# A second layer norm's scale and shift moved from VectorE to ScalarE and GpSimd, with reordered attention queues

**Profiler page.** How to read it: one execution, slowest core, us unless ns; L and a number is a source line. 1 busy time by engine, 2 the same in 40 slices (tenths; PEclk the granted TensorE clock), 3 DMA queues, 4 the chain that set the end, 5 groups by cost and what they waited for, 6 DMA issues and landing times.

```text
span 263.5 us, 10876 instructions
## 1 busy us (share of the span) xinstructions
PE 220.8 (84%) x4167; PEld 172.3 (65%) x4167; DVE 195.1 (74%) x715; ACT 171.1 (65%) x365; POOL 120.4 (46%) x145
## 2 busy tenths in 40 slices
PE   0851799899999979999989983949999999999960
PEld 0531467656567556565665652639999999999950
DVE  2996338889899898898979999667789645545440
ACT  4269459689496893894966920236777687777710
POOL 7829900040460730814606408107657754545560
PEclk9997579999999999999999996598999999999996
DMA  6998000000030020110200201267837555545300
GB/s 180 301 371 235 2 1 5 2 2 5 16 113 5 33 94 6 62 66 26 101 6 33 94 5 61 80 180 202 278 111 265 159 155 135 142 127 145 99 4 0
DMA packets 17456, 25.75 MB, mean 98 GB/s; under 512 B 2747, under 2 KB 13117, under 8 KB 17410
## 3 DMA queue, kind: packets, MB, share of 16 engines
q1 hardware_dynamic: 13616, 16.12, 21.5%
q0 software_dynamic: 3360, 8.73, 9.3%
q10 hardware_dynamic: 434, 0.27, 0.5%
HBM read 14.78 MB, written 10.78 MB: 97 GB/s over the span
## 4 chain that ended last, share of the span: by engine, by line
PE 47%; DVE 25%; issue 11%; ACT 7%; SPq 3%; DMA 2%; POOLq 1%; POOL 1%; DVEq 0%
PE bank L1408 10%; PE bank L1417 9%; PE bank L1242 8%; DVE probs L747 6%; PE bank L1183 4%; ACT h_t L480 3%; DVE z_t L721 3%; PE bank L1295 2%; PE bank L1175 2%; PE bank L1280 2%; PE bank L1271 2%; DVE k_t L714 2%; SPq L253 2%; ACT exp_q L491 2%; ACT relu_q L486 2%
## 5 line engine op out<-in xcount | busy, mean ns | idle before, releaser
L440 POOL DMA_INDIRECT out_dram<-q_m,slot_token x39 | 39.7, 1018 | 27.0 <-DVE q_m L993 17.5
L393 POOL TENSOR_TENSOR guess<-var,minus_half 128x4 f32<-128x4 f32 x8 | 8.3, 1038 | 91.2 <-DVE var L803 91.2
L747 DVE TENSOR_TENSOR probs<-bank,causal 128x512 f32<-128x512 f32 x64 | 42.3, 682 | 7.7 <-PE bank L1242 7.6
L1242 PE MATMUL bank<-q_m,k_t 64*64 64x256 f32 x512 | 37.8, 414 | 6.7 <-issue 4.5
L1408 PE MATMUL bank<-q_m 128*128 128x128 f32 x312 | 42.7, 281 | 0.3 <-ACT q_m L581 0.3
L508 ACT ACTIVATE q_m<-q_t,slot_head 128x512 f32<-128x512 f32 x64 | 41.4, 711 | 0.2
L1417 PE MATMUL bank<-q_m,v_m 128*128 128x128 f32 x312 | 41.2, 275 | 0.0
L1408 PEld LDWEIGHTS bank<-q_m 128*128 128x128 f32 x312 | 39.4, 198 | 0.6 <-issue 0.6
L1417 PEld LDWEIGHTS bank<-q_m,v_m 128*128 128x128 f32 x312 | 38.0, 192 | 0.0
L410 POOL DMA_INDIRECT sorted_rows<-row_buf,slot_i x32 | 32.7, 1021 | 8.7 <-issue 7.2
L976 DVE COPY q_m<-w_all 128x512 f32 x39 | 17.2, 444 | 21.0 <-PE bank L1417 18.7
(11 more groups left out here) (211 smaller groups left out, 410.6 us busy)
## 6 DMA issues: line engine op xcount, KB each, us to landing
v_m<-sorted_rows SPq DMA_DIRECT2D x23, 196.0 KB, 2.4
x_all<-in_L_attn_x_dram SPq DMA_DIRECT2D x16, 128.0 KB, 4.3
w_all<-in_L_ffn_W_dram SPq DMA_DIRECT2D x1, 2048.0 KB, 9.6
probs<-sorted_rows SPq DMA_DIRECT2D x10, 196.0 KB, 2.8
sorted_rows<-zeros SPq DMA_DIRECT2D x8, 196.0 KB
q_m<-sorted_rows SPq DMA_DIRECT2D x6, 196.0 KB, 2.4
out_dram<-q_m,slot_token POOLq DMA_INDIRECT x39, 2.3
sorted_rows<-row_buf,slot_i POOLq DMA_INDIRECT x32
```

The lines of the kernel that those rows point to most:

```text
L440: pool.indirect_dma_start(out_rows, bass.IndirectOffsetOnAxis(ap=slot_token[ring][:], axis=0), y_row[ring], None, bounds_check=B * T - 1, ...
L747: V.tensor_tensor(probs[:, s, b, part], score_bank[part][:].rearrange("p (n t) -> p n t", n=2), causal[:].rearrange("p a t -> p (a t)").un ...
L1242: last = mm(score_bank[part][L * half:L * half + L, 4 * L * n:4 * L * n + 4 * L], k_t[par][rows, tok:tok + L], q_m[par][rows, 4 * half:4 * ...
```

**Timings so far.**

- time, median of 3 runs: 265.89 us (265.43 to 267.24)
- profiled execution: its time, its span: 265.3 us, 263.5 us
- TensorE busy: 220.8 us, 84%
- VectorE busy: 195.1 us, 74%
- ScalarE busy: 171.1 us, 65%
- GpSimd busy: 120.4 us, 46%
- chain that ended last: TensorE, VectorE, issue, ScalarE: 47%, 25%, 11%, 7%

**Reference program.**

```python
mod = (silu(c) @ wmod).reshape(2, 6, 1, 128)
sa, ca, ga, sb, cb, gb = mod[:, 0], ..., mod[:, 5]      # ga, gb are kept away from 0
h = layernorm(x) * (1 + ca) + sa                        # first norm
x = x + ga * linear_attention(h)                        # elu(q)+1, elu(k)+1, 16 heads of 8
h = layernorm(x) * (1 + cb) + sb                        # second norm: what the change moves
e = argmax(h @ Wg + bg)                                 # expert of each token
x = x + gb * (gelu(h @ W1[e]) @ W2[e])
```

**Change tried.** For all groups but the last, GpSimd writes the centred and scaled rows to a new tile `plain`. TensorE turns those rows, and ScalarE applies 1 + cb and sb, which are per-partition columns in that layout, as it takes the turned rows out of PSUM, in one pass for each batch element. For the rows that are scattered, GpSimd does the multiplication and the addition, between its scatters; VectorE does neither. Two columns more are made at the start. The queues of VectorE and TensorE in the attention steps are written in another order.

```diff
...
@@ -102,6 +102,8 @@
         c_bc = sb("c_bc", [P, B, P])
         sa_col = sb("sa_col", [P, B])
         ca1_col = sb("ca1_col", [P, B])
+        ss_col = sb("ss_col", [P, B])
+        cs1_col = sb("cs1_col", [P, B])
         mod_bc = sb("mod_bc", [P, B, 4, C])
         gate_a = sb("gate_a", [P, B, 2, C])
         gate_s = sb("gate_s", [P, B, 2, C])
@@ -129,6 +131,7 @@
         mean2, diff2, var2, guess2, newton2, rstd2 = (
             sb(n, [P, GT]) for n in ("mean2", "diff2", "var2", "guess2", "newton2", "rstd2"))
         xhat = sb("xhat", [P, GT, C])
+        plain = sb("plain", [P, GT, C])
         h_t = sb("h_t", [P, GT * P])
         relu_q = sb("relu_q", [P, GT * P])
         relu_k = sb("relu_k", [P, GT * P])
@@ -393,20 +396,29 @@
                 nc.gpsimd.tensor_tensor(guess2[:], var2[:], minus_half[:], ALU.pow).then_inc(guess2_ready, 1)
 
             def route_centre(r):
-                x1, h2 = row_buf[r % 2][:, :, C:2 * C], row_buf[r % 2][:, :, 0:C]
                 pool.wait_ge(norm2_ready, r + 1)
-                nc.gpsimd.tensor_tensor(h2, x1, mean2[:].unsqueeze(2).broadcast_to([P, GT, C]), ALU.subtract
+                wait_ge(pool, h2t_mm, r)
+                nc.gpsimd.tensor_tensor(plain[:], row_buf[r % 2][:, :, C:2 * C],
+                                        mean2[:].unsqueeze(2).broadcast_to([P, GT, C]), ALU.subtract
                                         ).then_inc(centred, 1)
 
             def route_scale(r):
-                h2 = row_buf[r % 2][:, :, 0:C]
                 pool.wait_ge(centred, r + 1)
-                nc.gpsimd.tensor_tensor(h2, h2, rstd2[:].unsqueeze(2).broadcast_to([P, GT, C]), ALU.mult
+                nc.gpsimd.tensor_tensor(plain[:], plain[:], rstd2[:].unsqueeze(2).broadcast_to([P, GT, C]), ALU.mult
                                         ).then_inc(plain_ready, 1)
+
+            def route_modulate(r, part):
+
+                pool.wait_ge([plain_ready, scaled][part], r + 1)
+                h2 = row_buf[r % 2][:, :, 0:C].rearrange("p (b s) c -> p b s c", b=B)
+                nc.gpsimd.tensor_tensor(h2, h2 if part else plain[:].rearrange("p (b s) c -> p b s c", b=B),
+                                        mod_bc[:, :, 2 - part, :].unsqueeze(2).broadcast_to([P, B, 2, C]),
+                                        [ALU.mult, ALU.add][part]).then_inc([scaled, h2_ready][part], 1)
 
             def route_scatter(r, t):
                 pool.wait_ge(gate_rows, 2)
                 pool.wait_ge(slots_ready, r + 1)
+                pool.wait_ge(h2_ready, r + 1)
                 pool.indirect_dma_start(sorted_rows, bass.IndirectOffsetOnAxis(ap=slot_i[r % 2][:, t:t + 1], axis=0),
                                         row_buf[r % 2][:, t, :], None).then_inc(scattered[r % 2], 16)
 
@@ -422,7 +434,13 @@
                     route_scale(g - 1)
                 if placed:
                     route_scatter(g - 2, 1)
+                if route:
+                    route_modulate(g - 1, 0)
+                if placed:
                     route_scatter(g - 2, 2)
+                if route:
+                    route_modulate(g - 1, 1)
+                if placed:
                     route_scatter(g - 2, 3)
                 if core:
                     route_root(g)
@@ -537,7 +555,14 @@
 
             def route_turned(r):
                 act.wait_ge(h2t_mm, r + 1)
-                nc.scalar.activation(h2_t[:], F0[:], ACT.Copy).then_inc(h2t_ready, 1)
+                if r == G - 1:
+                    nc.scalar.activation(h2_t[:], F0[:], ACT.Copy).then_inc(h2t_ready, 1)
+                    return
+                for b in range(B):
+                    cols = slice(2 * P * b, 2 * P * b + 2 * P)
+                    last = nc.scalar.activation(h2_t[:, cols], F0[:, cols], ACT.Identity, bias=ss_col[:, b:b + 1],
+                                                scale=cs1_col[:, b:b + 1])
+                last.then_inc(h2t_ready, 1)
 
             def step(g):
 
@@ -680,6 +705,8 @@
             dve.wait_ge(cols_mm, 1)
             V.tensor_copy(sa_col[:], F1[:, 0:B])
             V.tensor_scalar(ca1_col[:], F1[:, B:2 * B], 1.0, None, ALU.add)
+            V.tensor_copy(ss_col[:], F1[:, 2 * B:3 * B])
+            V.tensor_scalar(cs1_col[:], F1[:, 3 * B:4 * B], 1.0, None, ALU.add)
             V.tensor_copy(bg_bc[:], F2[:, 0:E])
 
             dve.wait_ge(root_ready, 1)
@@ -827,15 +854,6 @@
                 h2 = row[:, :, 0:C].rearrange("p (b s) c -> p b s c", b=B)
                 chain.link(V.tensor_tensor(h2, h2, mod_bc[:, :, 2, :].unsqueeze(2).broadcast_to([P, B, 2, C]),
                                            ALU.mult))
-                V.tensor_tensor(h2, h2, mod_bc[:, :, 1, :].unsqueeze(2).broadcast_to([P, B, 2, C]),
-                                ALU.add).then_inc(h2_ready, 1)
-
-            def route_modulate(r):
-                dve.wait_ge(plain_ready, r + 1)
-                h2 = row_buf[r % 2][:, :, 0:C].rearrange("p (b s) c -> p b s c", b=B)
-                V.tensor_tensor(h2, h2, mod_bc[:, :, 2, :].unsqueeze(2).broadcast_to([P, B, 2, C]),
-                                ALU.mult).then_inc(scaled, 1)
-                dve.wait_ge(scaled, r + 1)
                 V.tensor_tensor(h2, h2, mod_bc[:, :, 1, :].unsqueeze(2).broadcast_to([P, B, 2, C]),
                                 ALU.add).then_inc(h2_ready, 1)
 
@@ -1012,8 +1030,6 @@
                 front = 0 <= g + 1 < G
                 route = 1 <= g < G
                 if core:
-                    core_state(g, 2)
-                    core_probs(g, 0, 1, 0)
                     core_probs(g, 0, 1, 1)
                 if route:
                     route_newton(g - 1, 1)
@@ -1027,21 +1043,20 @@
                     front_elu_q(g + 1)
                 if core:
                     core_probs(g, 1, 0, 0)
+                    core_probs(g, 1, 0, 1)
+                if front:
+                    front_elu_k(g + 1)
+                if core:
+                    core_state(g, 2)
+                if front:
+                    front_scan(g + 1, 0)
+                if core:
                     core_y(g, 0)
-                if front:
-                    front_elu_k(g + 1)
-                if core:
-                    core_probs(g, 1, 0, 1)
-                if route:
-                    route_modulate(g - 1)
-                if front:
-                    front_scan(g + 1, 0)
+                    core_probs(g, 1, 1, 0)
+                if front:
+                    front_scan(g + 1, 1)
                 if core:
                     core_state(g, 3)
-                if front:
-                    front_scan(g + 1, 1)
-                if core:
-                    core_probs(g, 1, 1, 0)
                     core_y(g, 1)
                     core_probs(g, 1, 1, 1)
                 if front:
@@ -1051,26 +1066,28 @@
                     route_argmax(g - 1, 2, F2)
                     route_argmax(g - 1, 3, F2)
                     route_argmax(g - 1, 4, F2)
+                if front:
+                    core_state(g + 1, 0)
+                if route:
                     route_argmax(g - 1, 5, F2)
                 if front:
                     front_den(g + 1, 0)
                 if route:
                     route_argmax(g - 1, 6, F2)
-                if front:
-                    core_state(g + 1, 0)
+                if core:
+                    core_y(g, 2)
+                if front:
                     front_den(g + 1, 1)
-                if core:
-                    core_y(g, 2)
+                if route:
+                    route_slots(g - 1, 1, F2)
+                if core:
                     core_y(g, 3)
                 if route:
-                    route_slots(g - 1, 1, F2)
+                    route_slots(g - 1, 2, F2)
                 if front:
                     front_den(g + 1, 2)
                 if route:
-                    route_slots(g - 1, 2, F2)
-                if front:
-                    core_probs(g + 1, 0, 0, 0)
-                    core_probs(g + 1, 0, 0, 1)
+                    route_slots(g - 1, 3, F2)
                 if g == -1:
                     dve.wait_ge(root_ready, 2)
                     first_rstd(TAIL)
@@ -1078,28 +1095,31 @@
                     first_w2()
                 if core:
                     core_rows(g)
+                if route:
+                    route_slots(g - 1, 4, F2)
+                if front:
+                    core_probs(g + 1, 0, 0, 0)
+                if core:
+                    core_x1(g)
+                if front:
+                    core_probs(g + 1, 0, 0, 1)
+                if core:
+                    route_stats(g)
+                if route:
+                    route_slots(g - 1, 5, F2)
+                if core:
+                    route_spread(g, 0)
+                if route:
+                    route_slots(g - 1, 6, F2)
+                if core:
+                    route_spread(g, 1)
+                    route_spread(g, 2)
```

(92 more changed lines are left out.)

**After the run.** Change in run time: +2.8%.

The changed kernel takes 274.54 us (median of 10 runs, 271.21 to 276.69) against 265.91 us. Some runs of either kernel fall in a slower state, so every ratio here compares the faster runs alone: 1.0279, 95% interval 1.023 to 1.0328. The kernel is slower by 2.8%, some 7.4 us, where 2.4% faster was forecast. The profiled execution took 276.87 us, 2.3 us above the median, so its rows are read for what waits on what, and the medians and ratios for sizes.

What follows compares the result with a forecast made beforehand. VectorE and TensorE were taken to share the limit of the attention steps, with a step floor of roughly 16 us. Seven steps gaining about 1 us each, expert stage unchanged, gave 265.9 - 6.4 = 259.5 us, between 255 and 264.5.

Steps and rivals of the forecast that it cites:

- GpSimd's extra time lies well inside a step and should not decide one: Attention steps: GpSimd's busy time rises from 7.09 to some 9.2 us per step, within a step of 17.3 us.
- Two passes of about 1.05 us: GpSimd in the attention steps: the scale and shift of the scattered rows add two passes of about 1.05 us per step.
- The two passes hold back the scatters: GpSimd's queue: scatters come later, about 2.1 us in the last step, where the first expert rows are fetched behind them.
- the strongest way to the other side: Late scatters plus new TensorE waits would give about 269 us; slower by over 1% was given 0.08.
- TensorE meets new waits in the new order: Attention steps: TensorE waits for states and y in the new queue order, about 0.7 us per step.
- The chain runs through VectorE for most of a step, and with a floor of roughly 16 us 1 us of its 1.3 is kept per step: Attention steps: VectorE loses 1.3 us in each of seven; about 1 us is kept per step, 6 to 7 us in all.
- ScalarE's price: Attention steps: two half passes of 0.56 us replace one of 0.597, about 0.5 us more; ScalarE stays under 14 us.

**Why the prediction was wrong.**

The forecast was 6.4 us faster; the kernel became 2.8% slower, some 7.4 us (ratio 1.0279). The main cause is GpSimd's two new passes: with them left out the kernel took 263.99 us, ratio 0.9927, so they cost 3.5%, some 9.4 us. Most of it goes with what they read while VectorE runs: with memsets of the same length in their place, which read nothing, it took 266.46 us, ratio 0.9995, so 2.8%, 7.6 us, came back. The largest piece, some 3.6 us, is two small VectorE instructions of the expert-tile table in the last step, which lasted until a pass was over. What is left, 0.7% or 1.8 us, is the passes' time in GpSimd's queue. That time weighs more in the attention steps: five of them took 88.25 us without the passes, 91.76 with memsets and 94.26 with the passes. The memset kernel was 1.7 us shorter behind the steps, 1.4 us of it in a stretch that TensorE went through at a granted clock of 0.81 in place of 0.51. So an estimate from these figures is 1.8 to 3.5 us for the queue time and 5.9 to 7.6 us for the rest.

- **GpSimd's extra time lies well inside a step and should not decide one.** This is the step that failed. It added GpSimd's busy time (7.1 us and 2.1 more of 17) and asked only whether it fits. But VectorE's instructions with both inputs in SBUF, met by one of the passes, ended only when the pass had ended: the product for the denominators took 1.33 us in place of 0.68, and two small instructions of the expert-tile table 2.11 and 1.88 us in place of 0.30 and 0.16. With the passes moved behind the scatters in the last step alone, the two were back at 0.30 and 0.16 us and the kernel took 270.39 us, ratio 1.0142: the table is 1.4%, some 3.6 us. The Trainium skill has this rule, in "SBUF — State Buffer", section "Who interferes with whom": a VectorE instruction with two SBUF inputs contends with a GpSimd instruction that reads SBUF, and not with one that only writes. The traces agree: the product takes 0.682 us beside memsets and 1.176 on the mean beside the passes. The trace before held a warning: an instruction of the table at 159.66 us took 1.52 us beside a GpSimd pass, and one of the same shape 0.41 us in the expert stage.
- **Two passes of about 1.05 us.** They took 1.29 and 1.32 us on the mean, 0.5 us more per step. The duration was taken from a pass of another access pattern; whether the pattern is the reason was not tried. This is the smaller error.
- **The two passes hold back the scatters**, named as the strongest way to the other side. The mechanism was there, but not where it was put. The forecast had it delay the first expert rows; in the steps, the row buffer of two groups ago was wanted again before its fourth scatter had landed, and VectorE waited 5.4 us, in three waits. In one step of 18.8 us the chain of waits ran for 14.2 us through GpSimd's queue and the landing of that scatter. With memsets in place of the passes 3.1 us of such waits stayed.
- **TensorE meets new waits in the new order.** It does (6.5 us in all at the denominators), yet the old order of both queues, with the passes on GpSimd, was no faster: 274.35 us, ratio 1.0299. The order decides where the passes cost: in the old one five steps took 88.85 us, near the 88.07 before, and the loss lay in the table and behind it, there in part unexplained.
- **The chain runs through VectorE for most of a step, and with a floor of roughly 16 us 1 us of its 1.3 is kept per step.** Also wrong, and it would have spoiled the forecast by itself. In the step that was read, the pieces of the chain add up to 7.8 us of VectorE and 6.0 of TensorE in 17.3. Without the passes on any engine, and in the new order, TensorE was busy 16.1 us on the mean of steps that took 17.0 to 18.4, and led the chain (14.2 of 17.0 us in one of them); five steps took 88.25 us against 88.07 before, and the whole kernel gained 0.7%, not 2.4%. In the old order without the passes it gained nothing (268.75 us, ratio 1.0056): there the chain runs through ScalarE's queue, in which the copy of the turned rows is 0.4 us longer. When VectorE is relieved, the next chains give steps of the same length.
- **ScalarE's price** was right: 0.560 us for each half, 1.02 us in place of 0.60.

What stays open is how the passes' 6.0 us in the five steps split. Queue time alone, as memsets between the scatters, cost them 3.5 us; the passes behind all scatters, with no wait for a scatter left and the product still held (1.21 us on the mean), cost them 3.5 us too (91.70 us; that kernel took 268.37 us, ratio 1.011). Between the passes the scatters themselves took 1.21 and 1.25 us in place of 0.97, so a part of the 2.5 us that separates passes from memsets may be queue time as well.

**What to carry to other kernels.**

Before a pass is moved from VectorE to GpSimd, look in VectorE's queue for instructions with two SBUF inputs that will run at the same time, above all short ones on the critical path: here they ended only with GpSimd's pass. Reordering VectorE's queue moved the stall to another instruction; what it cost depended on whether anything waited there (the old order lost 1.0 us in five steps, 88.85 us with the passes against 87.86 without, and at the table as much as the new one). Follow GpSimd's own queue too, to the last transfer behind the new pass and to what waits for it. Replacing the moved pass by a memset of the same length separates what its reads cost from what its queue time costs, if the rest of the queue keeps its lengths. And when the engine that leads a step is relieved, add up the chain by engine and read the next one (here TensorE's 14.2 of 17 us, and ScalarE's queue) before counting the relief as gain.

**What the runs showed of the hardware that was not expected.**

- The length of an instruction did not matter for the stall: digits, over 1x18 elements on one partition, took 1.88 us in place of 0.16, much like t_skip over 1x144 (2.11 in place of 0.30).
- t_skip is recorded to start at 169.88 us, 0.67 us before the pass that holds it (170.55), while a scatter of GpSimd was running, and still ended only at 171.99, after that pass. In the kernel before it stood at the same distance from the start of a scatter, 0.36 us, with no pass behind the scatter, and took 0.30 us; with a memset behind the scatter (0.37 us) it took 0.29. Recorded spans on GpSimd are rough, and whether the pass takes hold before its recorded start was not tried.
- Instructions with one input in PSUM were not touched: the causal-mask passes took 0.686 us on the mean in the kernel after and 0.682 before.
- GpSimd's scatters took 1.21 and 1.25 us behind the passes in the steps and 0.97 behind memsets of the same length; no run shows why.
